# A four-layer gated model on one core: feed-forward weights loaded during the stage in front, and the result stored group by group

**Profile.** The page is one execution under the profiler, slowest core; times in us unless marked ns, Lnnn a source line. Parts: engine busy times, 40 slices in busy tenths (PEclk is TensorE's granted clock), DMA queues, the critical chain, the costliest instruction groups (busy, mean ns, idle before and its releaser), DMA issues. The chain is left out here.

```text
span 2828.1 us, 40494 instructions
## 1 busy us (share of the span) xinstructions
PE 2204.2 (78%) x12940; PEld 1456.0 (51%) x12941; DVE 1253.9 (44%) x3716; ACT 1066.9 (38%) x2765; POOL 1007.7 (36%) x1008
## 2 busy tenths in 40 slices
PE   7999859960999688886999888886602988669797
PEld 5666534530555355564666555554201555458553
DVE  6777556640111366654221555544363000145532
ACT  4666611110333166664222566665100222045232
POOL 6887633323111155553000443444201233128400
PEclk9999979985999899998999999998655999875699
DMA  3110000006111200002000000000022333323101
GB/s 122 48 39 9 1 27 0 0 12 242 50 38 41 83 13 16 16 2 71 7 0 0 23 9 16 9 2 1 32 89 91 82 92 92 73 88 95 38 0 60
DMA packets 82769, 122.05 MB, mean 43 GB/s; under 512 B 12044, under 2 KB 66095, under 8 KB 79024
## 3 DMA queue, kind: packets, MB, share of 16 engines
q1 hardware_dynamic: 72768, 103.06, 11.3%
q0 software_dynamic: 9552, 16.95, 2.7%
q10 hardware_dynamic: 288, 0.00, 0.0%
HBM read 89.42 MB, written 31.48 MB: 43 GB/s over the span
## 5 line engine op out<-in xcount | busy, mean ns | idle before, releaser
L712 ACT ACTIVATE a_p<-a_s_ps,a_negm 128x128 f32<-128x128 f32 x1536 | 443.1, 420 | 199.2 <-DVE a_negm L516 117.7
L419 POOL TENSOR_TENSOR a_fold<-a_p 128x512 f32<-128x512 f32 x192 | 243.9, 1270 | 166.9 <-ACT a_p L712 166.9
L884 PE MATMUL a_w_ps<-c_ident,a_p 128*128 128x128 f32 x1536 | 244.7, 289 | 35.3 <-ACT a_p L712 32.8
L884 PEld LDWEIGHTS a_w_ps<-c_ident,a_p 128*128 128x128 f32 x1536 | 187.9, 148 | 93.5 <-ACT a_p L712 54.1
L162 PE MATMUL f_h_ps<-f_xT,f_w 128*128 128x512 f32 x512 | 225.6, 599 | 9.2 <-ACT f_xT L132 4.8
L665 ACT ACTIVATE a_pT<-a_w_ps 128x512 f32<-128x512 f32 x256 | 161.1, 630 | 95.3 <-PE a_w_ps L884 93.1
L139 ACT ACTIVATE f_h<-f_h_ps,f_b 128x512 f32<-128x512 f32 (+1 forms) x128 | 88.0, 688 | 255.6 <-PE f_h_ps L162 255.6
L516 DVE TENSOR_REDUCE a_negm<-a_s_ps 128x4 f32<-128x512 f32 x256 | 162.3, 677 | 46.5 <-PE a_s_ps L875 46.5
L162 PEld LDWEIGHTS f_h_ps<-f_xT,f_w 128*128 128x128 f32 x512 | 97.8, 193 | 127.0 <-issue 126.6
L520 DVE CUSTOM_DVE_ANT_0 a_s_ps<-a_s_ps,in_sb_rel 128x128 f32<-128x128 f32 x512 | 130.6, 320 | 60.0 <-PE a_s_ps L875 60.0
L1361 DVE SCALAR_TENSOR_TENSOR ro_h<-ro_u_ps,ro_xs,ro_sg 128x512 f32<-128x512 f32 x39 | 29.3, 751 | 244.9 <-PE ro_u_ps L1422 244.9
(11 more groups left out here) (375 smaller groups left out, 4433.9 us busy)
## 6 DMA issues: line engine op xcount, KB each, us to landing
ce_w<-in_f_w SPq DMA_DIRECT2D x16, 1024.0 KB, 8.0
in_sb_cT<-in_ctxT SPq DMA_DIRECT2D x16, 512.0 KB, 4.2
ga_nm<-neg_max_dram SPq DMA_DIRECT2D x64, 128.0 KB, 3.0
slot_rows<-pad SPq DMA_DIRECT2D x13, 387.0 KB, 6.8
ro_xs<-slot_rows SPq DMA_DIRECT2D x39, 129.0 KB, 2.1
rows_dram<-rows SPq DMA_DIRECT2D x4, 1056.0 KB, 12.0
x_sb<-in_x SPq DMA_DIRECT2D x4, 1024.0 KB, 9.3
ro_wg<-in_f_gate SPq DMA_DIRECT2D x1, 4096.0 KB, 13.8
```

The lines of the kernel that those rows point to most:

```text
L419: G_.tensor_tensor(fold1[:, two, :, :], p[:, u % 2, two, :, 0:S // 2], p[:, u % 2, two, :, S // 2:S], ALU.add).then_inc(s["fold1"], 1)
L712: e = nc.scalar.activation(p[:, u % 2, i, a, :], s_ps[:, i, a, :], ACT.Exp, scale=(1.0 if rel is None else -1.0), bias=negm[:, u % 2, i, a ...
L884: last = nc.tensor.transpose(bank(u, i)[:, a * P:(a + 1) * P], p[:, u % 2, i, a, :], ident[:, :])
```

**Old kernel.**

- median of 3 runs: 2836.16 us (2835.28 to 2837.7)
- the profiled execution's own time: 2830.27 us, span 2828.1 us
- mean granted TensorE clock: 0.884 of full speed
- PE busy: 2204.2 us (78%)
- DVE, ACT, POOL busy: 44%, 38%, 36%
- DMA: 122.05 MB, mean 43 GB/s
- ScalarE copy of 128x512 out of PSUM (L665): 630 ns mean of 256
- one DMA issue on SPq (L69, L70): 424 and 432 ns
- SPq at one end-of-stage barrier (L992, the shorter of two): 0.5 us
- last write of `x` by VectorE ends: 2812.63 us

**Reference program.**

```
for layer in range(4):
    x = x + tanh(g_xattn[layer]) * attention[layer](layernorm(x), ctx)
    x = x + tanh(g_ffn[layer])   * ffn[layer](layernorm(x))
# ffn[0]: a shared SwiGLU FFN (256 -> 512 -> 256) plus one of 8 routed experts of the same shape per token (top 1)
# ffn[1]: dense, relu, 256 -> 1024 -> 256
# ffn[2]: 8 experts (256 -> 1024 -> 256) that choose their tokens by capacity
# ffn[3]: dense, relu, 256 -> 1024 -> 256, weights and activations rounded to e4m3, sums to float16
# attention[3]: gated (mLSTM-like) attention with 4 heads
```

**Modification.** The weights of the shared, routed and dense feed-forwards get buffers that are allocated ahead of their stage, and one semaphore each (three for the routed experts). Their DMAs are issued on SyncE in the stage in front: the shared FFN's at chunk 6 of the first attention, the routed gate and up weights at the start of the shared stage, the routed down weights at the start of routing (in the space that the shared FFN's weights leave), the first dense FFN's at chunk 4 of the second attention, the last dense FFN's at pair 8 of 16 of the gated attention. The stages only wait on the semaphores. The result is stored inside the last dense stage: after each group of four tiles its 0.5 MB go out. Each new set of semaphores brings a barrier of all engines where it is freed.

```diff
-def dense_ffn(nc, phase, x, ident, neg_half, eps, gate, w1, b1_cols, w2, b2_rows, F, e4m3, prefetch=None):
+class DenseInputs:
+
+
+    def __init__(self, nc, ctx, phase, F):
+        KF = F // P
+        self.w1 = ctx.enter_context(nc.sbuf_tensor(f"{phase}_w1", [P, KD, F], F32))
+        self.w2 = ctx.enter_context(nc.sbuf_tensor(f"{phase}_w2", [P, KF, D], F32))
+        self.b1 = ctx.enter_context(nc.sbuf_tensor(f"{phase}_b1", [P, KF], F32))
+        self.b2 = ctx.enter_context(nc.sbuf_tensor(f"{phase}_b2", [P, D], F32))
+        self.loaded = named_semaphores(nc, ctx, phase, "loaded")["loaded"]
+
+    def load(self, sp, w1, b1_cols, w2, b2_rows):
+        sp.dma_start(self.b1[:, :], b1_cols).then_inc(self.loaded, 16)
+        sp.dma_start(self.b2[:, :], b2_rows).then_inc(self.loaded, 16)
+        sp.dma_start(self.w1[:, :, :], w1).then_inc(self.loaded, 16)
+        sp.dma_start(self.w2[:, :, :], w2).then_inc(self.loaded, 16)
+
+
+def dense_ffn(nc, phase, x, ident, neg_half, eps, gate, given, F, e4m3, beside=None):
...
-        @block.sync
-        def _(sp):
-            sp.dma_start(b1_sb[:, :], b1_cols).then_inc(s["weights"], 16)
-            sp.dma_start(b2_sb[:, :], b2_rows).then_inc(s["weights"], 16)
-            sp.dma_start(w1_sb[:, :, :], w1).then_inc(s["weights"], 16)
-            sp.dma_start(w2_in[:, :, :], w2).then_inc(s["weights"], 16)
-            if prefetch:
-                prefetch(sp)
+        if beside:
+            @block.sync
+            def _(sp):
+                beside(sp, s["x_new"])
...
-                dve.wait_ge(s["weights"], 64)
...
-                dve.wait_ge(s["weights"], 64)
+                dve.wait_ge(given.loaded, 64)
...
-            act.wait_ge(s["weights"], 64)
+            act.wait_ge(given.loaded, 64)
...
-            pe.wait_ge(s["weights"], 64)
+            pe.wait_ge(given.loaded, 64)
...
+    def load(self, sp, ln_w, ln_b, router_w, w_gate, w_up, w_down):
+        for dst, src in ((self.lnw[:, :], ln_w), (self.lnb[:, :], ln_b), (self.wr[:, :, :], router_w),
+                         (self.wg[:, :, :], w_gate), (self.wu[:, :, :], w_up), (self.wd[:, :, :], w_down)):
+            sp.dma_start(dst, src).then_inc(self.loaded, 16)
...
-            for dst, src in ((lnw_sb[:, :], ln_w), (lnb_sb[:, :], ln_b), (wr_sb[:, :, :], router_w),
-                             (wg_sb[:, :, :], w_gate), (wu_sb[:, :, :], w_up), (wd_sb[:, :, :], w_down)):
-                sp.dma_start(dst, src).then_inc(s["weights"], 16)
+            beside(sp)
...
-            pool.wait_ge(s["weights"], 96)
+            pool.wait_ge(given.loaded, 96)
...
-            pe.wait_ge(s["weights"], 96)
+            pe.wait_ge(given.loaded, 96)
...
+        @block.sync
+        def _(sp):
+            beside(sp)
+
...
-            sp.dma_start(wg_sb[:, :, :], w_gate).then_inc(s["gate_in"], 16)
-            sp.dma_start(wu_sb[:, :, :], w_up).then_inc(s["up_in"], 16)
-            sp.dma_start(wd_sb[:, :, :], w_down).then_inc(s["down_in"], 16)
             prefetch(sp)
...
-                        pe.wait_ge(s["down_in"], 16)
+                        pe.wait_ge(experts_in[2], 16)
...
-            pe.wait_ge(s["gate_in"], 16)
-            pe.wait_ge(s["up_in"], 16)
+            pe.wait_ge(experts_in[0], 16)
+            pe.wait_ge(experts_in[1], 16)
...
+                if i == 8:
+                    beside(sp)
...
+            if ch == 6:
+                shared_in.load(sp, rows_of("f0_lnw"), rows_of("f0_lnb"), A["f0_router"], A["f0_sh_gate"], A["f0_sh_up"], A["f0_sh_down"])
...
+        shared = ctx.enter_context(ExitStack())
+        shared_in = SharedInputs(nc, shared, "sh_in")
         softmax_attention(nc, "a0", c, x, xattn_gate(0), A["ctxT"], given, x_sems, rest_of_x_and_fill, **a0)
         with ExitStack() as both:
+            with ExitStack() as experts:
+                expert_sems = named_semaphores(nc, experts, "experts", "gate up down")
+                experts_in = (expert_sems["gate"], expert_sems["up"], expert_sems["down"])
+                wg = experts.enter_context(nc.sbuf_tensor("ro_wg", [P, E, KD * FE], F32))
+                wu = experts.enter_context(nc.sbuf_tensor("ro_wu", [P, E, KD * FE], F32))
+                down = experts.enter_context(ExitStack())
+                with ExitStack() as some:
+                    rows = some.enter_context(nc.sbuf_tensor("rows0", [P, B, ROW], F32))
+                    logits = some.enter_context(nc.sbuf_tensor("logits0", [P, E, B], F32))
+
+                    def load_gate_and_up(sp):
+                        sp.dma_start(wg[:, :, :], A["f0_gate"]).then_inc(experts_in[0], 16)
+                        sp.dma_start(wu[:, :, :], A["f0_up"]).then_inc(experts_in[1], 16)
+                    shared_ffn(nc, "sh", x, c.ident, c.neg_half, c.eps, ffn_gate(0), shared_in, rows, logits, load_gate_and_up)
+                    shared.close()
+                    wd = down.enter_context(nc.sbuf_tensor("ro_wd", [P, E, KE * D], F32, side="right"))
+
+                    def load_down(sp):
+                        sp.dma_start(wd[:, :, :], A["f0_down"]).then_inc(experts_in[2], 16)
+                    route(nc, "rt", c, logits, rows, slot_rows, slot_expert, pad_sems["out"], load_down)
+                routed_ffn(nc, "ro", c.ident, slot_rows, slot_expert, wg, wu, wd, experts_in, routed, load_a1)
             add_rows(nc, "ad0", x, routed, ffn_gate(0))
-        softmax_attention(nc, "a1", c, x, xattn_gate(1), A["ctxT"], given, **a1)
-        dense_ffn(nc, "f1", x, c.ident, c.neg_half, c.eps, ffn_gate(1), A["f1_w1"], A["f1_b1"], A["f1_w2"], rows_of("f1_b2"), 1024, False, load_a2)
+        dense = ctx.enter_context(ExitStack())
+        f1_in = DenseInputs(nc, dense, "f1_in", 1024)
+
+        def load_f1(sp, ch):
+            if ch == 4:
+                f1_in.load(sp, A["f1_w1"], A["f1_b1"], A["f1_w2"], rows_of("f1_b2"))
+        softmax_attention(nc, "a1", c, x, xattn_gate(1), A["ctxT"], given, None, load_f1, **a1)
+        dense_ffn(nc, "f1", x, c.ident, c.neg_half, c.eps, ffn_gate(1), f1_in, 1024, False, load_a2)
+        dense.close()
...
+        f3_in = DenseInputs(nc, ctx, "f3_in", 1024)
+        stored = named_semaphores(nc, ctx, "out", "stored")["stored"]
+
+        def load_f3(sp):
+            f3_in.load(sp, A["f3_w1"], A["f3_b1"], A["f3_w2"], rows_of("f3_b2"))
+
+        def store(sp, done):
+            for q in range(NG):
+                sp.wait_ge(done, G * q + G)
+                sp.dma_start(out[G * q:G * q + G].rearrange("b p d -> p b d"), x[:, G * q:G * q + G, :]).then_inc(stored, 16)
+            sp.wait_ge(stored, 16 * NG)
...
-            gated_attention(nc, "ga", c, x, xattn_gate(3), rows_of("a3_scale"), qT, cT, v, decay, thresh, neg_max_dram)
-        dense_ffn(nc, "f3", x, c.ident, c.neg_half, c.eps, ffn_gate(3), A["f3_w1"], A["f3_b1"], A["f3_w2"], rows_of("f3_b2"), 1024, True)
-        with ExitStack() as last:
-            stored = last.enter_context(nc.semaphore("stored"))
-            block = last.enter_context(nc.Block())
-
-            @block.sync
-            def _(sp):
-                for q in range(4):
-                    sp.dma_start(out[8 * q:8 * q + 8].rearrange("b p d -> p b d"), x[:, 8 * q:8 * q + 8, :]).then_inc(stored, 16)
-                sp.wait_ge(stored, 64)
+            gated_attention(nc, "ga", c, x, xattn_gate(3), rows_of("a3_scale"), qT, cT, v, decay, thresh, neg_max_dram, load_f3)
+        dense_ffn(nc, "f3", x, c.ident, c.neg_half, c.eps, ffn_gate(3), f3_in, 1024, True, store)
```

More of the change, by code:

```diff
@@ L43, in dense_ffn @@
         HDT = F8 if e4m3 else F32
-        w1_sb = sb("w1", [P, KD, F])
-        w2_in = sb("w2", [P, KF, D])
+        w1_sb, w2_in, b1_sb, b2_sb = given.w1, given.w2, given.b1, given.b2
         w2_sb = sb("w2q", [P, KF, D], F8) if e4m3 else w2_in
-        b1_sb = sb("b1", [P, KF])
-        b2_sb = sb("b2", [P, D])
         st = sb("st", [P, G, 6])
@@ L60, in dense_ffn @@
         y_ps = ctx.enter_context(nc.psum_tensor(f"{phase}_y_ps", [P, 2, 512], F32))
-        s = named_semaphores(nc, ctx, phase, "passed weights stats means var_eps rstd xn xT_ps xT_sb h_ps h_sb "
+        s = named_semaphores(nc, ctx, phase, "passed stats means var_eps rstd xn xT_ps xT_sb h_ps h_sb "
                                  "y_ps y_add y_quant x_new bias")
         block = ctx.enter_context(nc.Block())
-        @block.sync
-        def _(sp):
-            sp.dma_start(b1_sb[:, :], b1_cols).then_inc(s["weights"], 16)
-            sp.dma_start(b2_sb[:, :], b2_rows).then_inc(s["weights"], 16)
-            sp.dma_start(w1_sb[:, :, :], w1).then_inc(s["weights"], 16)
-            sp.dma_start(w2_in[:, :, :], w2).then_inc(s["weights"], 16)
-            if prefetch:
-                prefetch(sp)
+        if beside:
+            @block.sync
+            def _(sp):
+                beside(sp, s["x_new"])
         @block.gpsimd
@@ L986, in __call__, with __init__, sb, shared_ffn @@
         self.eng.wait_ge(self.sem, self.n)
```

(39 more changed lines are left out.)

**Outcome.** New time over old: 0.984, so faster.

The changed kernel took 2791.7 us (median of 4 runs, 2784.18 to 2795.57) against 2835.95 us before (median of 4): the ratio is 0.984, with a 95% interval from 0.9819 to 0.9861. That is 44 us less, where 39 were forecast.

What follows compares the result with a forecast made beforehand. The prediction took weights to block TensorE at four stage starts and the store to end the run. Savings of 25 + 6 + 6 + 5 less 3 us gave 39 of 2836 us: 2797 us, range 2788 to 2807.

Steps and rivals of the forecast that it cites:

- Routed weights: Routed stage's start: waits of 23.1 us, less under 1 us of row copy, and 2.95 us go, about 25 us.
- Dense weights: Two dense stages' first hidden matmuls: waits of 4.8 and 4.4 us less 2.6 us of staying copies, about 6 us saved.
- Shared weights: Shared stage's start: GpSimd's first normalisation no longer stands behind six issues and a 6.5 us landing; 3 us covered, 6 saved.
- The store: End of run: 8.0 us landing plus 1.3 us for three issues, less 4.2 us for a last 0.5 MB group, saves 5 us.
- Barriers and the queue: Some five more all-engine barriers cost about 3 us; 2 MB queued ahead of the gated stage's row loads taken as hidden.
- The 2 MB in front of the gated stage's row loads: Gated stage: 2 MB queued ahead of its row loads, taken as hidden, so no cost was counted.
- The way to slower that was named: Routed stage: TensorE at the lower clock for twelve of 39 tiles, some 5 us each, gives 2857 us; slower had chance 0.02.

Runs made afterwards that it cites:

- the small loads put back: The changed kernel, but the shared and both dense stages' weights are issued at the start of their own stages again: 2800.16 us, ratio 0.9894 to the kernel before.

**Why the prediction held, and which term of its sum was wrong.**

The main cause of the 44 us is idle time of TensorE at the start of the routed stage. There it had waited 23.1 us for 8 MB of gate and up weights and 2.95 us for 4 MB of down weights, all issued only when the stage began. With these loads put back into the stage the kernel gave 24 us of the gain back (ratio to the kernel before 0.9925 instead of 0.984), and the waits were there again with 22.1 and 2.5 us. With these loads alone moved forward the kernel took 0.9914 of the time before, 24 us less. Each of these two times is uncertain by 8 to 10 us. The traces say it closer: the routed stage was 24.5 us shorter with the change, and 25.1 us longer again with the loads put back. So this part is needed for rather more than half of the gain, and by itself enough for it.

Point by point:

- Routed weights, forecast 25 us: the stage went from 278.7 to 254.2 us, 24.5 us. Right. The gain is the whole wait, because nothing else filled it: from 675.4 to 698.4 us of the kernel before TensorE, VectorE and GpSimd were busy for 0 us and ScalarE for 1.65, while the DMA engines were 98% busy with 416 GB/s. 8 MB beside the shared stage did not slow it: it took 222.6 us in both traces without that transfer beside it, and 221.9 to 223.7 us in the four with it.
- Dense weights, forecast 6 us: the two waits of 4.8 and 4.4 us became 1.3 us each, 6.5 us. By the stages, as means of the three traces each with early and with late weights: the first dense stage 232.2 against 235.0 us, the last 152.1 against 155.7, together 6.3 us. Right.
- Shared weights, forecast 6 us: the idle time in front of the stage fell from 25.7 to 18.7 us, and rose to 25.5 with the load put back. 7 us, right within 1 us. The forecast counted 9 us from the first issue to the last landing and took 3 of them as covered by VectorE's statistics; it was 9.0 us (366.79 to 375.83), and the statistics cover 2 (368.98 to 370.99 in the changed kernel).
- The store, forecast 5 us: this step failed in its size. It took the median landing of a 1 MB store, 8.0 us, and three more issues at 0.43 us each, the price of a dense stage's weight load, against 4.2 us for a last group, the landing of a load of that size. But the trace of before had the four issues at 6.53 us together, and 7.2 us until the last landing behind them: 13.7 us where the forecast had 9.3, of which one issue of 0.37 us and 2.6 us are left, 3.0 us where it had 4.2. All three traces that store the 4 MB behind the last tile have these 13.7 us: with the routed weights alone moved, the four issues took 5.62 us and the wait 8.1, and as eight stores 8.91 and 4.8. The end of the run shrank from 15.5 to 5.2 us, 10.3 us. With the same block but all stores issued behind the last tile it was 15.9 us again, so it is the overlap with the stage that gives this gain, not the block that is gone.
- Barriers and the queue, forecast 3 us of cost: between the traces of before and after, the gaps in front of six stages grew by 0.3 to 0.8 us, 2.7 us in all (routing 0.4, routed 0.3, second attention 0.8, first dense 0.5, choosing of experts 0.4, last dense 0.3). The size is right, the reason is shown in part only, and that the two meet is partly luck. A new set of semaphores is freed in front of routing and of the second and the third attention, where the gaps grew by 0.4, 0.8 and 0.1 us, 1.3 us together, and at the end of the kernel. In front of the dense stages and of the choosing of experts no new set is freed; those gaps grew all the same in all five kernels that have the new buffers, by causes that were not tried. The routed stage's gap, 56.0 us before, lay between 56.0 and 56.4 in these five, so its 0.3 us is scatter, and the gap behind the choosing of experts shrank by 0.5 us. The 2 MB in front of the gated stage's row loads stayed hidden: the stage took 104.3 to 104.5 us in the three traces with them and 104.3 to 104.6 in the three without.

The sum by these measurements is 24.5 + 6.3 + 7.0 + 10.3 - 2.7 = 45.4 us against 44 measured. That it comes so close is partly luck: the two profiled executions differ by 37.8 us only (spans of 2828.1 and 2790.4), mainly because stages that the change does not touch differ too; the router of the choosing experts alone took 67.8 us instead of 65.4. The forecast of 39 us was low mainly because the store's term was short by 5 us, and the time, 2791.7 us, lay near the low end of the range, 2788 to 2807 us.

The way to slower that was named, TensorE staying at the lower clock for twelve routed tiles, did not come: the first gate group took 3.56 us at a granted clock of 0.50 (1.2 GHz), the second tile's 1.98 us at 1.00 (2.4 GHz). In the kernel before they took 3.78 and 1.98 us.

One reading of the two traces alone was wrong. The 512 hidden matmuls of the dense stages took 225.6 us before and 228.0 us after, which looked as if an earlier start cost clock. In four more traces they took 225.8 and 225.9 us with early weights, and 226.0 and 227.8 us with late ones. So the busy time does not follow the start; what sets it was not found.

The Trainium skill's page "DMA: Bandwidth & Descriptors" (Rules for kernel authors) says to issue a DMA early, compute, and wait on its semaphore late; the routed wait of 23.1 us that became 0.56 us agrees. The same page (Issuing engines are not separate DMA queues) calls the sequencer's time to start a DMA "usually small relative to the DMA itself". At the end of the kernel before the trace does not agree: of the 13.7 us from the first issue to the last landing, SyncE spent 6.53 us issuing the four stores.

**What to carry to other kernels.**

Look at each stage's start for a wait that ends with a weight DMA, and count all of it, less the copy or the turn that comes anyway, when nothing else can run there. Price the last store by the timeline of the queue, from the last write to the end, and not by a landing time and an issue time taken from other places of the kernel. Before a difference of 2 us between two traces gets a cause, see whether stages that the change does not touch differ as much.

**What the runs showed of the hardware.**

A DMA's issue on SyncE has no fixed price. Behind 12 MB of routed weights, issued 6 to 7 us earlier, and 1.5 MB of its own stage's loads, the 128 KB bias load of the second attention took 8.43 us to issue in the kernel before, and 0.44 us in the changed one, where the routed weights had long landed (timelines of SyncE's queue, before and then changed). With the routed weights put back it took 8.44 us again.

```profile
681.22 8.43 SPq L236 DMA_DIRECT2D in_sb_bo<-in_a_bo  x1
```

```profile
673.50 0.44 SPq L247 DMA_DIRECT2D in_sb_bo<-in_a_bo  x1
```

Eight stores of 0.5 MB in a row took 8.91 us to issue, four of 1 MB 6.53 us in one trace and 5.62 in another; with the wait behind them it was 13.7 us each time, so what the issue takes longer the wait is shorter.

The clock that TensorE is granted differs between runs of the same instructions. The third attention, which no experiment changes, took 403.4 us at a granted clock of 0.94 and 412.2 us at 0.92 (windows over that stage: length, busy time of PE, PEld, DVE, ACT, POOL, then granted clock, DMA share and GB/s; with the small loads put back, then with the store behind):

```profile
1541.66:1945.06 403.40, 327.50 (x2688) 216.00 (x2688) 223.00 (x1268) 249.60 (x736) 171.86 (x177) 0.94 0.03 10
```

```profile
1532.31:1944.51 412.20, 335.09 (x2688) 220.39 (x2688) 221.47 (x1268) 250.12 (x736) 171.57 (x177) 0.92 0.03 10
```

VectorE, ScalarE and GpSimd have the same busy time in both within 1%, TensorE 7.6 us more in the slower one. Such differences are as large as the gain of a whole small load, and they are why that gain was read from its own waits here. The Trainium skill's page "TensorE: Matmul & The Clock Gate" (Part 1: The HAM clock gate) says that the number of matmuls at the lower clock at a kernel's start varies between runs of one kernel. The routed stage's first up group agrees in kind, with 1.88 us in the changed kernel and 2.87 with the routed weights alone moved, behind the same wait of 56 us; these are two kernels, but their instructions in that stage are the same. What decides it in the third attention was not tried.
